# Diagonal products of the exponentials on GpSimd instead of VectorE

## What was changed

The products on the diagonal leave VectorE's list of instructions and enter GpSimd's. They keep their operands, their order, their waits and the semaphore that TensorE waits on. On GpSimd the product of quad n stands at the head of step n + 1, ahead of that step's squares. The table of step numbers is altered as well: many entries of the jobs move by one to a few steps, the last step is 479 instead of 480, and one group of seven extra matmuls moves from step 458 to 459. Three of the job rows are shown in part.

```diff
-WARM = {216: 3, 346: 1, 372: 1, 377: 3, 412: 1, 455: 1, 457: 2, 458: 7, 462: 7}
+WARM = {216: 3, 346: 1, 372: 1, 377: 3, 412: 1, 455: 1, 457: 2, 459: 7, 462: 7}
...
-    ("A", 2, dict(front=(-1, 0, 0), norm=(101, 118, 122, 218), route=(218, 220, 220, 220, 220), coef=223,
+    ("A", 2, dict(front=(-1, 0, 0), norm=(101, 118, 122, 218), route=(218, 223, 223, 223, 223), coef=223,
...
-    ("C", 5, dict(front=(394, 398, 399), norm=(402, 406, 414, 416), route=(415, 417, 417, 418, 419), coef=423,
+    ("C", 5, dict(front=(394, 398, 399), norm=(406, 407, 414, 416), route=(416, 416, 416, 416, 419), coef=423,
...
-        residual=480, own=dict(rectify=(465, 466, 469, 469, 469, 470, 472, 473), square=(469, 469, 469, 469,
-        472, 476, 476, 476)))),
+        residual=479, own=dict(rectify=(464, 466, 469, 469, 469, 470, 472, 472), square=(469, 469, 469, 469,
+        472, 479, 479, 479)))),
...
+            def diagonal(n):
+                group, c, g, held = quad_of(n)
+                pool.wait_ge(exps_done, n + 1)
+                if c == 0 and n == START[group]:
+                    pool.wait_ge(ediag_ready, ediags_through(g))
+                for col in diagonals_of(n):
+                    at = weights[:, n % WEIGHTS, :, col:col + P]
+                    nc.gpsimd.tensor_tensor(at, at, ediag[:, GH * g:GH * (g + 1), :], ALU.mult).then_inc(diag_done, 1)
...
             for step in range(STEPS):
+                if 1 <= step - HEAD_STEPS <= QUADS and diagonals_of(step - HEAD_STEPS - 1):
+                    diagonal(step - HEAD_STEPS - 1)
                 for job in JOBS:
                     token(job, step)
...
-            def diagonal(n):
-                group, c, g, held = quad_of(n)
-                dve.wait_ge(exps_done, n + 1)
-                if c == 0 and n == START[group]:
-                    dve.wait_ge(ediag_ready, ediags_through(g))
-                for col in diagonals_of(n):
-                    at = weights[:, n % WEIGHTS, :, col:col + P]
-                    v.tensor_tensor(at, at, ediag[:, GH * g:GH * (g + 1), :], ALU.mult).then_inc(diag_done, 1)
...
             def attend(n):
-                if 1 <= n <= QUADS and diagonals_of(n - 1):
-                    diagonal(n - 1)
                 if n - 4 in CHUNK_START[1:CHUNKS]:
```

More of the change, by code:

```diff
@@ L590 @@
         low=(188, 202), square_qk=(182, 203), largest=(198, 218), statistics=3, moments=16, power=21,
-        take_xt=35, take_low=37, bound=218, minus=218, fill=218))),
-    ("A", 2, dict(front=(-1, 0, 0), norm=(101, 118, 122, 218), route=(218, 220, 220, 220, 220), coef=223,
+        take_xt=35, take_low=37, bound=218, minus=218, fill=219))),
+    ("A", 2, dict(front=(-1, 0, 0), norm=(101, 118, 122, 218), route=(218, 223, 223, 223, 223), coef=223,
         hidden=(217, 218, 219, 219, 221, 222, 223, 224), spread=(224, 226, 227, 228), outs=(219, 220, 220, 221,
-        221, 222, 225, 226, 226, 227, 228, 229, 229, 229, 230, 230), residual=231, norm2=(231, 232, 236),
-        qk=(237, 238, 239, 240), value=(241, 241), norms=(244, 247), own=dict(xload=76, moments=106, power=112,
+        222, 222, 225, 226, 227, 227, 228, 229, 229, 229, 230, 230), residual=231, norm2=(231, 232, 236),
+        qk=(237, 238, 239, 240), value=(241, 241), norms=(244, 245), own=dict(xload=76, moments=106, power=112,
@@ L596 @@
         take_xt=168, take_low=204))),
-    ("A", 3, dict(front=(-2, -1, 0), norm=(216, 220, 225, 231), route=(232, 234, 235, 235, 237), coef=240,
-        hidden=(232, 233, 234, 235, 236, 242, 243, 246), spread=(242, 243, 245, 246), outs=(237, 237, 237, 239,
-        241, 243, 244, 244, 245, 245, 245, 247, 247, 247, 247, 248), residual=249, norm2=(250, 253, 254),
+    ("A", 3, dict(front=(-2, -1, 0), norm=(216, 223, 225, 231), route=(232, 234, 234, 235, 236), coef=240,
+        hidden=(232, 233, 234, 235, 236, 242, 243, 246), spread=(241, 242, 244, 246), outs=(237, 237, 237, 239,
+        241, 243, 244, 244, 245, 245, 245, 247, 247, 247, 247, 247), residual=249, norm2=(250, 253, 254),
@@ L600 @@
         qk=(255, 256, 257, 258), value=(259, 259), norms=(261, 262), own=dict(xload=134))),
-    ("A", 4, dict(front=(0, 0, -1), norm=(237, 244, 249, 250), route=(251, 251, 256, 258, 259), coef=260,
-        hidden=(250, 251, 252, 253, 254, 260, 263, 264), spread=(262, 263, 264, 265), outs=(255, 256, 257, 258,
-        259, 261, 262, 265, 265, 265, 266, 266, 266, 266, 267, 267), residual=267, norm2=(269, 271, 272),
+    ("A", 4, dict(front=(0, 0, -1), norm=(237, 244, 249, 250), route=(251, 251, 256, 259, 259), coef=260,
+        hidden=(250, 251, 252, 253, 254, 260, 263, 264), spread=(262, 263, 264, 265), outs=(255, 255, 257, 258,
+        259, 261, 262, 265, 265, 265, 265, 266, 266, 266, 266, 267), residual=267, norm2=(269, 271, 272),
@@ L606 @@
         hidden=(270, 271, 272, 273, 279, 282, 283, 284), spread=(280, 282, 283, 284), outs=(275, 275, 276, 276,
-        277, 278, 280, 281, 283, 285, 285, 286, 286, 287, 287, 287), residual=287, norm2=(289, 291, 291),
+        277, 278, 280, 281, 283, 285, 285, 285, 286, 286, 286, 287), residual=287, norm2=(289, 291, 291),
         qk=(293, 294, 295, 296), value=(297, 297), norms=(299, 300))),
-    ("C", 0, dict(front=(260, 264, 268), norm=(279, 285, 288, 290), route=(292, 292, 292, 292, 294), coef=296,
+    ("C", 0, dict(front=(257, 264, 268), norm=(277, 285, 288, 290), route=(292, 292, 292, 294, 294), coef=296,
@@ L610 @@
         hidden=(289, 291, 292, 298, 301, 302, 303, 304), spread=(301, 302, 303, 305), outs=(292, 292, 292, 299,
-        300, 301, 302, 304, 304, 304, 305, 305, 306, 306, 307, 309), residual=309)),
+        300, 301, 303, 304, 304, 304, 304, 305, 307, 307, 307, 309), residual=310)),
     ("A", 6, dict(front=(-1, 0, 0), norm=(285, 289, 304, 307), route=(308, 310, 311, 312, 312), coef=313,
-        hidden=(308, 309, 310, 311, 312, 313, 314, 316), spread=(315, 316, 317, 318), outs=(310, 311, 312, 314,
@@ L614 @@
-        315, 315, 315, 317, 317, 318, 318, 319, 319, 319, 320, 320), residual=322, norm2=(322, 324, 325),
+        hidden=(308, 309, 310, 311, 312, 313, 315, 316), spread=(314, 316, 317, 318), outs=(310, 311, 312, 314,
+        314, 315, 315, 317, 317, 318, 318, 319, 320, 320, 320, 320), residual=322, norm2=(322, 324, 325),
         qk=(327, 328, 329, 331), value=(332, 332), norms=(334, 335))),
     ("A", 7, dict(front=(0, 2, 0), norm=(302, 310, 319, 322), route=(324, 324, 324, 326, 326), coef=327,
-        hidden=(323, 324, 325, 326, 333, 336, 337, 338), spread=(333, 336, 337, 339), outs=(326, 328, 329, 331,
@@ L618 @@
-        331, 333, 334, 334, 335, 335, 337, 339, 340, 340, 340, 340), residual=340, norm2=(341, 344, 346),
+        hidden=(323, 324, 325, 326, 333, 336, 337, 338), spread=(333, 336, 337, 338), outs=(326, 328, 329, 331,
+        331, 333, 334, 334, 335, 335, 339, 339, 340, 340, 340, 340), residual=340, norm2=(341, 344, 346),
         qk=(347, 348, 349, 350), value=(351, 351), norms=(353, 354))),
-    ("C", 1, dict(front=(280, 303, 307), norm=(311, 331, 339, 341), route=(341, 342, 344, 344, 344), coef=346,
-        hidden=(342, 343, 344, 345, 352, 354, 355, 356), spread=(352, 354, 355, 356), outs=(347, 348, 349, 353,
-        353, 353, 354, 354, 355, 355, 357, 357, 358, 358, 359, 360), residual=362)),
@@ L623 @@
-    ("C", 2, dict(front=(314, 315, 321), norm=(337, 348, 359, 361), route=(362, 362, 363, 365, 365), coef=367,
+    ("C", 1, dict(front=(283, 303, 306), norm=(311, 331, 339, 341), route=(341, 342, 345, 345, 345), coef=346,
+        hidden=(342, 343, 344, 345, 352, 354, 356, 357), spread=(353, 355, 356, 357), outs=(347, 348, 350, 352,
+        353, 353, 354, 354, 355, 355, 357, 357, 358, 358, 360, 360), residual=362)),
+    ("C", 2, dict(front=(314, 314, 321), norm=(337, 348, 359, 361), route=(361, 365, 365, 365, 366), coef=367,
@@ L624 @@
         hidden=(362, 363, 364, 365, 366, 367, 368, 369), spread=(368, 371, 372, 373), outs=(363, 364, 365, 366,
[L625 to L628, removed]
@@ L629 @@
-    ("C", 4, dict(front=(377, 381, 393), norm=(394, 397, 398, 400), route=(403, 403, 404, 404, 407), coef=407,
-        hidden=(401, 402, 403, 404, 405, 406, 407, 411), spread=(408, 409, 410, 412), outs=(403, 403, 406, 408,
-        409, 409, 409, 410, 410, 411, 412, 413, 413, 414, 415, 415), residual=415)),
-    ("C", 5, dict(front=(394, 398, 399), norm=(402, 406, 414, 416), route=(415, 417, 417, 418, 419), coef=423,
-        hidden=(417, 418, 419, 421, 422, 423, 425, 426), spread=(424, 425, 426, 431), outs=(418, 419, 420, 420,
-        421, 421, 422, 424, 427, 427, 428, 428, 429, 429, 433, 433), residual=434)),
@@ L635 @@
[L635 to L640, removed]
-        residual=480, own=dict(rectify=(465, 466, 469, 469, 469, 470, 472, 473), square=(469, 469, 469, 469,
-        472, 476, 476, 476)))),
+        366, 367, 367, 368, 369, 371, 373, 373, 374, 374, 375, 375), residual=378)),
@@ new lines @@
```

(17 more changed lines are left out.)

## The program it belongs to

```python
x = x + 0.5 * ffn(layernorm(x))
x = x + attention(layernorm(x))
x = x + 0.5 * ffn(layernorm(x))
```

```python
attn = einsum('bhqd,bhkd->bhqk', q, k) * SCALE
diff = pos[None, :] - pos[:, None]
diff = where(diff > 0, 0.0, diff)
attn = attn + diff * slopes[:, None, None] * MAX_BIAS
out = einsum('bhqk,bhkd->bhqd', softmax(attn), v)
```

## The kernel as it stood

| | before |
|---|---|
| median of three runs | 741.53 us |
| the profiled execution's own time | 744.83 us |
| its span | 743.0 us |
| TensorE matmul busy | 693.1 us (93%) |
| VectorE busy | 440.6 us (59%) |
| ScalarE busy | 541.8 us (73%) |
| GpSimd busy | 203.5 us (27%) |

### Its profile

How to read it: one execution, slowest core, us unless ns; L and a number is a source line. 1 busy time by engine, 2 the same in 40 slices (tenths; PEclk the granted TensorE clock), 3 DMA queues, 4 the chain that set the end, 5 groups by cost and what they waited for, 6 DMA issues and landing times. The chain is left out here.

```text
span 743.0 us, 14129 instructions
## 1 busy us (share of the span) xinstructions
PE 693.1 (93%) x5390; PEld 373.2 (50%) x5390; DVE 440.6 (59%) x1164; ACT 541.8 (73%) x469; POOL 203.5 (27%) x174
## 2 busy tenths in 40 slices
PE   4898899999999998999999999999998999998987
PEld 3786544554454444455545444454453444543576
DVE  4578836546767758558377483474644444535554
ACT  2677788767778678768786796877877888787614
POOL 1114423333233332333223223223122211230320
PEclk8799999998999999999999999999999999999999
DMA  8012522021273401205123102032422000010100
GB/s 264 1 30 69 185 73 64 27 86 41 74 180 72 131 26 33 88 7 128 30 63 92 50 19 86 20 93 55 105 48 65 3 4 20 10 50 20 38 16 19
DMA packets 41005, 46.07 MB, mean 62 GB/s; under 512 B 9186, under 2 KB 27210, under 8 KB 40802
## 3 DMA queue, kind: packets, MB, share of 16 engines
q1 hardware_dynamic: 39058, 43.70, 21.5%
q10 hardware_dynamic: 1872, 1.39, 0.6%
HBM read 25.48 MB, written 19.32 MB: 60 GB/s over the span
## 5 line engine op out<-in xcount | busy, mean ns | idle before, releaser
L1494 ACT ACTIVATE weights<-f_scores 128x2048 f32<-128x2048 f32 (+6 forms) x220 | 400.0, 1818 | 110.8 <-PE f_scores L1095 107.4
L1116 PE MATMUL f_acc<-weights,v_res 128*9 128x512 f32 (+7 forms) x1920 | 233.2, 563 | 5.1 <-DVE f_o_out L1888 3.4
L1259 PEld LDWEIGHTS f_bank_o<-w_out,f_hid 128*128 128x128 f32 x928 | 118.3, 192 | 74.1 <-issue 66.1
L1259 PE MATMUL f_bank_o<-w_out,f_hid 128*128 128x128 f32 x928 | 135.5, 286 | 1.5 <-POOL f_hid L1533 0.7
L1095 PE MATMUL f_scores<-q_op,k_full 25*128 25x512 f32 (+10 forms) x1344 | 116.8, 391 | 16.4 <-ACT weights L1494 11.7
L1897 DVE TENSOR_TENSOR weights<-weights,ediag 128x512 f32<-128x512 f32 x128 | 93.4, 732 | 46.1 <-ACT weights L1494 45.3
L1533 POOL TENSOR_TENSOR f_hid<-f_hid,f_relu 128x512 f32<-128x512 f32 x52 | 73.7, 1418 | 158.7 <-DVE f_hid L1760 158.7
L1095 PEld LDWEIGHTS f_scores<-q_op,k_full 25*128 25x128 f32 (+1 forms) x1344 | 56.5, 184 | 79.6 <-ACT weights L1494 50.8
L1533 POOL TENSOR_TENSOR f_hid<-f_relu 128x512 f32<-128x512 f32 x52 | 58.2, 1119 | 135.9 <-ACT f_relu L1409 135.9
L1066 PE MATMUL f_bank_h<-xn_t,w_hi 128*128 128x512 f32 x224 | 83.6, 455 | 3.2 <-DVE xn_t L1649 2.6
L1760 DVE TENSOR_TENSOR f_hid<-f_relu,f_bank_c 128x512 f32<-128x512 f32 x54 | 37.0, 686 | 73.0 <-ACT f_relu L1409 27.5
(11 more groups left out here) (251 smaller groups left out, 738.0 us busy)
## 6 DMA issues: line engine op xcount, KB each, us to landing
q_parts<-f_parts SPq DMA_DIRECT2D x18, 256.0 KB
k_parts<-f_parts SPq DMA_DIRECT2D x18, 256.0 KB
q_op<-q_parts SPq DMA_DIRECT2D x48, 96.0 KB
k_full<-k_parts SPq DMA_DIRECT2D x48, 96.0 KB
o_scratch<-f_o_out SPq DMA_DIRECT2D x124, 18.0 KB
x_ln<-in_L_attn_x_dram SPq DMA_DIRECT2D x8, 256.0 KB, 3.1
rope<-const_rope SPq DMA_DIRECT2D x1, 2048.0 KB, 10.7
x_scratch<-f_res SPq DMA_DIRECT2D x8, 256.0 KB, 2.4
```

The lines of the kernel that those rows point to most:

```text
L1116: last = nc.tensor.matmul(acc[BLOCK * j:BLOCK * j + VW, 0:cols], v_res[:, c // HALVES, kt, col:col + VW], weights[:, n % WEIGHTS, j, at:at ...
L1259: last = nc.tensor.matmul(made[:, t * P:(t + 1) * P], hid[:, m, t * P:(t + 1) * P], w_out[:, m, :], start=(m == 0 and t == (2 * side if jo ...
L1494: nc.scalar.activation(weights[:, n % WEIGHTS, :, cols], scores[:, :, cols], ACT.Exp).then_inc(exps_done, 1)
```

## On the chip

Change in run time: +1.1%.

The kernel became slower: 750.71 us in the median of four runs (747.93 to 754.76) against 741.15 us of before, a ratio of 1.0111 with a 95% interval of 1.0073 to 1.0148. That is 0.7 us above the predicted range. The profiled execution has a span of 751.3 us against 743.0 us.

What follows compares the result with a forecast made beforehand. TensorE was taken to bound the kernel where the change acts. From 741.5 us, 3.4 us of waits were taken away and 1.7 us given back for the last quad and late squares: 739.8 us, predicted as 740, range 733 to 750 us.

Steps and rivals of the forecast that it cites:

- TensorE bounds the kernel, and the products hardly show in its waits: Attention: TensorE busy 97.9 us from 300 to 400 us; diagonal products cause 1.4 us of its waits, exponentials 11.7 us.
- A product costs 1418 ns on GpSimd, 182 us in all: GpSimd in attention: 128 diagonal products, each costing what its product of two different f32 tiles costs, about 182 us.
- the 61 us that I had: GpSimd where it is fullest: busy time was to rise from 32 to about 61 us in a 100 us stretch.
- A product has a whole exponential of time before TensorE reads it, so it stays off the path: Attention: TensorE reads weights two steps later, so an 1818 ns exponential covers the 1418 ns product if GpSimd is on time.
- Nearly all of the moved work lies off the path: Attention: 93.4 us of products leave VectorE, and nearly none of the moved work was to delay TensorE.
- some waits for VectorE, about 2 us, go away: TensorE: about 2 us of other waits for VectorE vanish, such as part of 3.4 us for the copied accumulator.
- the sum is 739.8 us: Whole kernel: 741.5 us, less 3.4 us of waits, plus 1.7 us given back, makes 739.8 us.
- The 0.7 us that I gave back at the last quad: End of attention: the last quad is read one step after its exponential, which was to cost 0.7 us.
- The rival: GpSimd's in-order queue: products caught behind waiting squares delay TensorE; a tenth of 182 us showing gives 758 us; no own chance.

## Afterwards

### Why the prediction was wrong

The main cause: a product on GpSimd holds up VectorE's instructions with two inputs in SBUF and its scalar forms (one tile, with a constant or one value per row), and they feed TensorE. VectorE's 1036 unchanged instructions took 402.5 us instead of 347.2 us. With the same GpSimd work on tiles that nobody waits for, the kernel took 752.17 us; with three fills (spare tiles set to zero) in place of each product, about as long, which read nothing and which TensorE did wait for, 736.35 us. So what GpSimd does at these places, with all else kept, makes 750.71 - 736.35 = 14.4 us. With the altered table of step numbers and the products on VectorE TensorE was idle for 739.5 - 693.7 = 45.8 us, with the products on GpSimd as well for 57.5 us. Five waits of 1.8 to 2.8 us, 11.3 us together, come near the difference of 11.7 us; without the products on GpSimd, or with fills there, no wait in attention is over 1.3 us. One thing the runs do not separate: a product is one instruction and its fills are three. But an instruction on two tiles (`f_kept`) ran whole, in 0.18 us, inside a single fill of 0.42 us.

- *TensorE bounds the kernel, and the products hardly show in its waits.* Right for the kernel before, with 1.4 us in two places. But it does not follow that the move is nearly free: it changes when VectorE's other work is done. (Of the 46.1 us that VectorE stood idle ahead of its products, 45.3 us were for an exponential; the sum did not use it.)
- *A product costs 1418 ns on GpSimd, 182 us in all.* Mis-sized: 1301 ns, 166.4 us. The row it was taken from, the squares of two different tiles, was itself partly time in which GpSimd was held: without VectorE's products the same squares fell from 1418 to 1289 ns. GpSimd's load, 52.3 us from 300 to 400 us, came out below the 61 us that I had.
- *A product has a whole exponential of time before TensorE reads it, so it stays off the path.* Right for the products but one. TensorE waited for one product, 2.7 us; it took 2.99 us instead of 1.28 us, beside two VectorE instructions that read two SBUF tiles each, so it seems to be one that VectorE held.
- *Nearly all of the moved work lies off the path; some waits for VectorE, about 2 us, go away, and the sum is 739.8 us.* This is the step that failed. I took the two engines as independent: I gave VectorE 93.4 us back and charged it nothing. It was held for 55.3 us, in the chains of the router, the normalisation and the copies behind them, and in the 84 steps of attention that follow its first 36 the kernels whose GpSimd multiplies lost 13 to 18 us on the others. In the first 36 the kernels without products on VectorE were 2 to 6 us ahead. That may be the relief, but a granted clock of 0.90 against 1.00 from 165 to 200 us goes with it, so its cause is left open. The waits for VectorE that I took away are hardly there: freed of the products and with fills on GpSimd, the kernel took 736.35 us against 737.05 us, 0.7 us less and within the noise, where my sum has 1.7 us. The 0.7 us that I gave back at the last quad did not show: from the start of the last exponential to the end it is 47.1 us before and 46.7 us after.
- *The rival: GpSimd comes to the products late, 758 us.* The right direction by the wrong mechanism. A queue nearly as full with the same waits, but with fills, costs nothing that can be seen: 736.35 us against 737.05 us with the products on VectorE and the same table.
- *The altered table* had no term in my sum. Alone it took the kernel to 737.05 us, 4.3 us faster than before. So the 750.71 us is a loss of about 14 us from the move and a gain of about 4 us from the table.

The profile before held a warning that I read past: VectorE's products had a median of 686 ns, a mean of 732 ns and a maximum of 2907 ns, while ScalarE's exponentials, most of them of one size, had a median of 1877 ns and a maximum of 1887 ns. All of VectorE's products have one size, so the spread says that something held some of them.

The Trainium skill describes such a hold in the page "SBUF — State Buffer", section "Who interferes with whom": VectorE and GpSimd share a pair of SBUF ports, "A DVE instruction with two SBUF inputs contends with a GpSimd instruction that reads SBUF, not with one that only writes it", and copies and scalar forms can contend too. By that rule, the trace agrees: `f_kept`, with two SBUF inputs, took 1.29 us beside a product and 0.18 us beside fills, while VectorE's 54 products with an operand in PSUM took 686 ns on average before and 685 ns after, and its statistics of a tile in SBUF (`BATCH_NORM_STATS2`, one input) 281 and 280 ns. The same section says that whoever comes first has the ports for the whole instruction; the centring instruction that ended with the square at 342.14 us agrees.

The stalls reach TensorE's clock as well, but no part of the loss can be read from it. Right after an idle 2.58 us a pair of matmuls took 1.20 us instead of 0.73 us, with the granted clock at 1.2 instead of 2.4 GHz for part of the time. That the stall brought the clock down is seen in the order of events, and not tested by a run of its own. From 300 to 500 us the granted clock was 0.97 against 1.00 before, but from 165 to 200 us it was 1.00 against 0.90, over the whole execution 0.980 against 0.978, and TensorE was busy for 693.8 against 693.1 us.

### What to carry to other kernels

Before work goes from VectorE to GpSimd, count the VectorE instructions beside it that have two inputs in SBUF or are scalar forms. Here such an instruction often stood until a GpSimd instruction of 1.0 to 1.3 us ended, and a chain of small ones stood again and again: four centring instructions of 1.11 us together took 2.81 us in one place and 4.77 us in another. A free engine in the busy shares is not a free engine if its work holds up one whose results are waited for. To tell contention from lateness, run the moved work on tiles that nobody uses, and run a filler of the same length that reads nothing in its place.

### What the runs showed that was not expected

One VectorE instruction was not let in between GpSimd instructions that follow each other without a gap. In the timeline of the kernel after, VectorE and GpSimd:

```profile
481.67 3.00 DVE L1869 TENSOR_TENSOR f_within<-f_bound,allowed 16x1 f32<-16x1 f32 x1
...
480.90 1.28 POOL L1590 TENSOR_TENSOR weights<-weights,ediag 128x512 f32<-128x512 f32 x1
482.14 1.28 POOL L1533 TENSOR_TENSOR f_hid<-f_hid,f_relu 128x512 f32<-128x512 f32 x1
483.39 1.27 POOL L1590 TENSOR_TENSOR weights<-weights,ediag 128x512 f32<-128x512 f32 x1
```

A comparison of 16 x 1 elements, 0.14 us at its shortest, took 3.00 us and ended with the third GpSimd instruction. The same line took 6.42 us at 80.7 us of the span, through six of them. Why is open, for it is no rule for all. Where four centring instructions met four GpSimd instructions without a gap, each was let in at the end of one and the next was held by the next (VectorE, GpSimd, TensorE):

```profile
403.68 4.77 DVE L1607 TENSOR_SCALAR xn<-f_x,mean,rstd 128x128 f32<-128x128 f32 x4
408.37 0.68 DVE L1899 COPY f_o_out<-f_acc 128x512 f32<-128x512 f32 x1
...
403.43 1.22 POOL L1549 TENSOR_TENSOR f_squares<-f_roped 128x512 bf16<-128x512 f32 x1
404.62 1.28 POOL L1590 TENSOR_TENSOR weights<-weights,ediag 128x512 f32<-128x512 f32 x1
405.86 1.28 POOL L1537 TENSOR_TENSOR f_parts<-f_roped,f_parts 128x512 fp32r<-128x512 f32 x1
407.10 1.27 POOL L1590 TENSOR_TENSOR weights<-weights,ediag 128x512 f32<-128x512 f32 x1
...
409.31 0.54 PE L1116 MATMUL f_acc<-weights,v_res 128*9 128x208 f32 x8 [1.87 <-ACT weights L1494]
```

Either way a product put right ahead of other GpSimd work, which is how the move put it ahead of the squares, can hold VectorE's chain for both.
